# Where the feed-forward opens: table load, last token norm and low parts in another order

### What does this kernel compute?

```python
x = x + cross_attention(layernorm(x), ctx)      # top 32 of 512 keys
x = x + wave_attention(layernorm(x))            # gated by a sigmoid, then @ Wout.T + bout
h = gelu(layernorm(x) @ ternary(W1).T + b1)     # exact gelu, 512 -> 2048
x = x + h @ ternary(W2).T + b2                  # 2048 -> 512
```

### Which lines change?

Three orders change, and one instruction is added. On ScalarE a Gelu of one element per partition (`ones` to `rsum`) is put behind the high part of the seventh wave tile, in the step of the last gate. The norm of tile 7 goes from before the first Gelu of the feed-forward to before the second. On VectorE the low part of tile 2 comes one `add_wave` earlier, and with it those of tiles 3, 4 and 5. The norms, turns and products stay as they are.

```diff
@@ ScalarE, in the loop over gates (n = 0 to 2 * DC)
                     act.activation(wout_hi[:, :, :], woutraw[:, :, :], ACT.Copy).then_inc(wout_hi_ok, 1)
+                if n == 2 * DC - 1:
+
+                    act.wait_ge(rinv_ok, NT)
+                    act.activation(rsum[:, :], ones[:, :], ACT.Gelu)
             ln3(0)
             ln3(1)
             for t in range(6):
                 xt_part(2 * NT + t, t, bank[2 + t % 2])
-                ln3(t + 2)
+                if t < 5:
+                    ln3(t + 2)
 
             for n in range(2 * FC):
+                if n == 1:
+                    ln3(7)
                 act.wait_ge(up_ps, n + 1)
@@ VectorE
-            for t in range(3, NT):
+            for t, turned in ((3, (0,)), (4, (1, 2)), (5, (3,)), (6, (4,)), (7, (5,))):
                 add_wave(t)
-                xt_lo_part(2 * NT + t - 3, t - 3, bank[2 + (t - 3) % 2])
-            xt_lo_part(2 * NT + 5, 5, bank[2 + 5 % 2])
+                for r in turned:
+                    xt_lo_part(2 * NT + r, r, bank[2 + r % 2])
```

### What does the profiler show before the change?

One profiled execution on the slowest core, in us unless ns is written; L12 is line 12 of the kernel. 1 busy time (PEld: TensorE's weight loads), 2 busy tenths in 40 slices (PEclk: granted clock), 3 DMA queues, 4 the chain that ended last, 5 costly groups with the idle time before them and its releaser, 6 DMA issues.

```text
span 467.5 us, 6291 instructions
## 1 busy us (share of the span) xinstructions
PE 449.0 (96%) x2146; PEld 352.9 (75%) x2146; DVE 325.5 (70%) x594; ACT 253.3 (54%) x391; POOL 225.6 (48%) x265
## 2 busy tenths in 40 slices
PE   6999989899999999889999999999989999999996
PEld 2588655588888888778888888887768888888884
DVE  4898679699999999978998883646762222532224
ACT  1777959577878887776787456433541122111111
POOL 6703098497779777834001851324226643333330
PEclk9999999999999999999999999999999999999999
DMA  7998623254445433470970200000000000100002
GB/s 226 413 346 299 259 103 112 69 162 127 117 137 133 116 114 95 174 226 1 356 273 19 96 1 22 1 0 0 2 0 1 0 0 1 55 37 0 0 1 90
DMA packets 23328, 48.94 MB, mean 105 GB/s; under 512 B 2689, under 2 KB 2689, under 8 KB 22273
## 3 DMA queue, kind: packets, MB, share of 16 engines
q1 hardware_dynamic: 23296, 48.55, 31.2%
HBM read 46.44 MB, written 2.10 MB: 104 GB/s over the span
## 4 chain that ended last, share of the span: by engine, by line
PE 65%; DVE 20%; ACT 5%; issue 4%; POOL 2%; DMA 2%; DVEq 0%; SPq 0%; ACTq 0%
PE bank L1243 10%; PE bank L1245 10%; PE bank L1244 10%; PE bank L1676 6%; PE bank L1690 6%; PE bank L1692 6%; PE bank L1677 6%; DVE mt_lo L998 4%; PE bank L1258 4%; DVE work L1011 3%; DVE mx L1007 3%; PE bank L1250 2%; POOL nat_lo L428 2%; PE bank L1336 2%; DVE s_t L1018 1%
## 5 line engine op out<-in xcount | busy, mean ns | idle before, releaser
L428 POOL TENSOR_TENSOR nat_lo<-ctxr,nat_hi 128x512 fp32r<-128x512 f32 x64 | 83.9, 1338 | 21.0 <-ACT nat_hi L612 20.6
L794 ACT ACTIVATE g<-bank,b1c 128x512 f32<-128x512 f32 x32 | 22.1, 689 | 91.3 <-PE bank L1692 91.3
L1223 DVE CAST g_hi<-g 128x512 fp32r<-128x512 f32 x32 | 13.7, 427 | 76.9 <-ACT g L794 76.8
L483 POOL TENSOR_SCALAR w2s<-w2t 128x512 fp32r<-128x512 int8 x32 | 19.8, 618 | 68.4 <-PE bank L1677 68.4
L1676 PE MATMUL bank<-w2s,g_lo 128*128 128x512 f32 x128 | 50.2, 392 | 1.8 <-DVE g_lo L1225 1.8
L1690 PE MATMUL bank<-xt_lo,w1s 128*128 128x512 f32 x128 | 50.8, 397 | 0.0
L1692 PE MATMUL bank<-xt_hi,w1s 128*128 128x512 f32 x128 | 50.7, 396 | 0.0
L1677 PE MATMUL bank<-w2s,g_hi 128*128 128x512 f32 x128 | 50.2, 393 | 0.0
L588 ACT ACTIVATE mt_hi<-bank 128x512 fp32r<-128x512 f32 x64 | 37.8, 595 | 18.5 <-PE bank L1416 18.1
L998 DVE TENSOR_TENSOR mt_lo<-bank,mt_hi 128x512 fp32r<-128x512 f32 x64 | 43.5, 681 | 4.9 <-ACT mt_hi L588 4.5
L1416 PEld LDWEIGHTS bank<-ident,ctxr 128*128 128x128 f32 x256 | 30.5, 141 | 12.9 <-issue 4.9
(11 more groups left out here) (233 smaller groups left out, 1204.8 us busy)
## 6 DMA issues: line engine op xcount, KB each, us to landing
ctxr<-ctx SPq DMA_DIRECT2D x64, 256.0 KB, 2.9
wab<-w1T SPq DMA_DIRECT2D x4, 1024.0 KB, 10.7
wab<-w2T SPq DMA_DIRECT2D x4, 1024.0 KB, 5.3
wgraw<-wgT SPq DMA_DIRECT2D x4, 1024.0 KB, 5.4
wst<-w1T SPq DMA_DIRECT2D x4, 1024.0 KB, 7.6
wst<-w2T SPq DMA_DIRECT2D x4, 1024.0 KB, 6.6
resid<-x SPq DMA_DIRECT2D x4, 512.0 KB, 6.2
out<-resid SPq DMA_DIRECT2D x8, 256.0 KB, 2.2
```

What stands on the lines that cost most here:

```text
L428: pool.tensor_tensor(nat_lo[:, par, c, :], ctxr[:, b % 4, c, :], f(nat_hi[:, par, c, :]), ALU.subtract).then_inc(nat_lo_ok, 1)
```

### What were the times without the change?

| | |
|---|---|
| time, median of 3 runs | 469.08 us (467.82 to 469.44) |
| the profiled execution's own time | 469.23 us |
| its span in the profile | 467.5 us |
| TensorE busy | 449.0 us (96%) |
| VectorE busy | 325.5 us (70%) |
| ScalarE busy | 253.3 us (54%) |
| GpSimd busy | 225.6 us (48%) |
| chain of work that ended last, by engine | PE 65%, DVE 20%, ACT 5%, issue 4% |
| granted TensorE clock | 9 (in tenths, 9 is 90% or more) in all 40 slices |

### Did it help?

New time over old: 0.9952, so close to no change.

| | before | after |
|---|---|---|
| time, median (5 runs each) | 469.08 us (467.82 to 469.44) | 466.67 us (466.23 to 467.14) |
| ratio, 95% interval | | 0.9952 (0.9936 to 0.9967) |
| span of the profiled execution | 467.5 us | 464.5 us |
| TensorE: first up product to first down product, start to start | 6.91 us | 4.60 us |

The kernel is 2.41 us faster by the medians. In the two profiled executions the spans differ by 3.0 us, and 0.67 us of that is there already at the high part of the seventh wave tile (321.74 before, 321.07 after), in front of everything that the change touches. It is the time between the starts of the first matmul of the feed-forward's first layer and the first matmul of its second layer.

The account below looks back on a forecast made before the run. TensorE was taken to bound the kernel around the change. Gaps of 0.30 + 1.57 = 1.87 us, up to 0.4 more for overlap, less 0.2 for the last norm, gave 2.1 us: 469.08 - 2.1 = 467.0 us, range 466.0 to 467.9.

Parts of the forecast that it names:

- the part named as the cause: On ScalarE before the first feed-forward Gelu: the early table load, taking 1.28 us off the line of norm, load and Gelu.
- The step that failed: On ScalarE, the idle Gelu between two wave_hi copies takes the 1.28 us load; the first Gelu then starts near 343.3.
- The sum of the gaps: On TensorE where the feed-forward opens: every gap moves the end, and 0.30 + 1.57 = 1.87 us of gaps go.
- gaps of 0.30 and 1.57 us: TensorE idle before the second-last turn (0.30 us, low part on VectorE) and before the first down product (1.57 us, Gelu's low part).
- the last norm's new place: On ScalarE behind the first Gelu and copy: the norm ends about 345.4, near TensorE's last turn, costing 0.2 us at most.
- The overlap term: On TensorE: up to 0.4 us more, since a first matmul overlaps what runs before it when nothing stalls it.
- The rival: Norms behind the early load want another table; loads of 1.28 us add about 1.6 us, 470.7 us; chance of slower 0.04.
- The steady part: TensorE from the last output projections to the end: nearly gapless apart from the feed-forward's opening, and bounding the kernel.

### Why was the prediction right, and where its reason was not?

**The time.** 467.0 us was forecast, in a range of 466.0 to 467.9, and 466.67 us measured; faster by over 0.3% had a chance of 0.76, and the ratio is 0.9952 (0.9936 to 0.9967). The size came from adding up TensorE's idle gaps, and that sum does not depend on which part of the change closes them. So it could be right while the part named as the cause was not.

**The main cause is the place of the last norm on ScalarE; the early table load adds nothing to it.** In the kernel before, the norm of the last tile stood in front of the feed-forward's first Gelu. ScalarE goes through its instructions in order, and this norm could not start until GpSimd had its bias, at 343.93, when the up product that Gelu needed had been over for 0.6 us; the load and Gelu queued behind it. With only this norm moved behind the first Gelu the kernel took 467.08 us against 468.79 us of before (ratio 0.9960, 0.9948 to 0.9971), and the interval on TensorE from the start of the first up product (the feed-forward's first layer) to that of the first down product (its second layer) fell from 6.91 to 5.09 us: 1.82 of the 2.31 us of the whole change. The forecast counted this move as a cost of up to 0.2 us and not as a gain.

**The step that failed** is the one that gave the gain to the table load: the idle Gelu between the last two wave tiles was to take the load of 1.28 us off the line of the last norm, load and first Gelu, so that Gelu could start when its up product ends. The load fits there, as forecast, but it need not be there. With the norm and the low parts moved and no early load the interval was 4.60 us, and the time 466.67 us, both the same as with the whole change. The load did not wait for the up product: in that kernel it ran from 341.85 to 343.13, while ScalarE had nothing else to do and the up product ran to 343.07. With the norm alone moved it ran from 341.04 to 342.32, beside an up product that ended at 342.27. The kernel before showed this already, at its first gate, in a row that the prediction did not use; the timeline of ScalarE there:

```profile
284.01 0.38 ACT L753 ACTIVATE conv<-bank 128x256 f32<-128x256 f32 x1 [0.45 <-PE bank L1245]
284.41 1.28 ACT L769 ACT_TABLE_LOAD   x1
287.21 0.69 ACT L769 ACTIVATE gate<-bank,bqg 128x512 f32<-128x512 f32 x1 [1.52 <-PE bank L1245]
```

The load for the sigmoid ends at 285.69, and the gate waits 1.52 us more for TensorE. So the 1.28 us of the load were on the path only because the norm kept it from starting earlier. The early load helps where the norm stays: with it alone the interval fell to 5.48 us. The two parts remove overlapping waits; 1.82 and 1.43 us do not add up. The early load together with the low parts, the norm in its old place, was not run.

**The sum of the gaps**, by which every gap of TensorE moves the end, was right for the whole change, and wrong for its parts. The forecast was 1.87 us for the gaps of 0.30 and 1.57 us, up to 0.4 us for a matmul that follows without a stall, less up to 0.2 us for the last norm's new place: 2.1 us. Measured in the traces, from start to start, are 0.46 us between the first up product's last matmul and the turn of tile 6, which is its transposition on TensorE (0.69 to 0.23 us), 1.82 us between the turn of tile 7 and the first down product (2.17 to 0.35 us) and 0.03 us from one turn to the other: 2.31 us. The overlap term came out whole (2.31 - 1.87 = 0.44 us); the norm's new place cost nothing, since the norm ended 0.23 us before the turn started. But the gap of 0.30 us had no worth of its own: with the low parts alone moved it closed, the gap behind it grew to 2.07 us, and the interval stayed at 6.91 us. The chain through the last norm ended the stretch whatever TensorE did before. Once the norm was out of the way, the same edit brought 0.49 us.

**The rival**, norms behind the early load that want another table, did not come: the norms and copies from 325.42 on run without a load, and the whole kernel has five loads, as before. The Trainium skill says so too, on its page "ScalarE: Activation LUTs", section "Table sets: the hidden batching unit": cheap functions such as identity and copy are in every set. The trace agrees, with five loads in all. That page also gives, in its section "What ACT_TABLE_LOAD costs", about 1283 ns for the load and about 1380 ns for a drain beside it, some 2.66 us per switch. The trace agrees with the first figure (1.28 us) and shows no second one here: before, the norm started at 343.93 and took 0.82 us, the load followed at 344.76 and Gelu at 346.06, 1.30 us after the load started.

**The steady part** kept its pace, as the forecast took for granted: 115.17 us from the first down product to the start of the last matmul, before and after.

**What stays open.** The medians and the intervals on TensorE do not agree to the last half microsecond: the early load alone should bring 1.43 us and brought 0.89, the low parts alone should bring 0 and the kernel took 0.79 us more. In the six traces (before, after, and four kernels with parts of the change) the high part of the seventh wave tile starts anywhere from 320.74 to 322.37 us, in front of every instruction that was moved or added; from there to the first up product all six take 19.40 to 19.43 us, and from the first down product to the last matmul 115.17 to 115.20 us. So the traces show no effect of the edits outside the interval, and a spread of 1.6 us in front of them that is large enough for such differences. With one trace of each kernel, why a median moved by 0.79 us is not shown.

### What carries over to other kernels?

When an engine's instruction waits late for something that the instruction behind it does not need, look first at the order of the two; it may free more than the visible cost next to it, here the table load, which hid itself once the way was free. Gaps that follow one another on the bounding engine need not each be worth their length: find the chain that ends the last one, since here closing the earlier gap only lengthened the later one until that chain was cut. And an early table load bought 1.43 us here while a late norm stood in front of the first use, and nothing once that norm was moved and the engine had 1.27 us of idle time right before it.

### What was not expected of the hardware?

The cast of the first Gelu's output on VectorE, the same 128x512 in each step of the feed-forward, took 0.66 us after the change, and 0.43 us in each of the other 31 steps. It overlapped GpSimd's widening of a weight tile; the timelines of VectorE and GpSimd after:

```profile
343.34 0.66 DVE L1230 CAST g_hi<-g 128x512 fp32r<-128x512 f32 x1 [0.60 <-ACT g L801]
...
343.10 0.62 POOL L479 TENSOR_SCALAR w1s<-w1t 128x512 fp32r<-128x512 int8 x1
```

The other two kernels with the moved norm show the same: a cast of 0.62 us that overlaps the GpSimd instruction, and in all three it ends 0.28 to 0.29 us after GpSimd does. In the kernel before, and in the two with the norm in its old place, GpSimd is done before the cast starts, and the cast takes 0.43 us. In the other 31 steps of all six traces no such cast overlaps a GpSimd instruction, and each takes 0.42 to 0.43 us. The overlap fits what the Trainium skill says on its page "SBUF — State Buffer", section "Who interferes with whom": a cast on VectorE and a GpSimd instruction can contend for a shared pair of ports, and the second one waits for the first. No run here moved the GpSimd instruction by itself, so this is a reading of six traces and not a test. It cost nothing, as the low part was done at 344.04 + 0.69 = 344.73 and TensorE came to it at 345.07.
